# First attention: q and k split into a rounded part and a rest, scores in three fp32r passes

### What does this kernel compute?

```python
normed = x * rsqrt(mean(x * x, axis=-1) + EPS)          # x: layernorm of the residual stream
qkv = normed @ W_qkv.T + b_qkv                          # -> q, k, v: (8, 512, 16, 64)
scores = einsum('bqhd,bkhd->bhqk', q, k)
scores = where(causal_mask, -inf, scores)
attn = softmax(scores, axis=-2)                         # over q
z = einsum('bhqk,bkhd->bqhd', attn, v)
out = z.reshape(..., 1024) @ W_o.T + b_o
# around it: x + 0.5*moe(ln(x)); x + attn0(ln(x)); x + 0.5*moe(ln(x));
#            x + 0.5*ffn(ln(x)); x + attn1(ln(x)); x + 0.5*ffn(ln(x))
```

### Which lines change?

ScalarE writes the rounded part of q and of k (`part_hi`: PSUM plus bias, into an fp32r tile), and VectorE the rest (`part_lo`: PSUM plus bias minus the rounded part). Scores are k_hi·q_hi + k_hi·q_lo + k_lo·q_hi, with the two heads alternating inside each pass. k is projected in bank 7 and no longer in bank 4; the transposes of y and of the output move from bank 7 to bank 4. V groups stay in bank 7 and come before q's projection in TensorE's stream. In VectorE's stream `inverse`, `split_z` and the V bias move up behind the first mask. The one semaphore `misc` becomes `vb` and `xo`. The second attention, which used q2 and k2, takes other tiles that lie idle then.

```diff
-        q2 = [sb(f"q2_{i}", [P, S]) for i in range(2)]
-        k2 = [sb(f"k2_{i}", [P, S]) for i in range(2)]
+        q_hi, q_lo, k_hi, k_lo = ([sb(f"{n}{i}", [P, S], F32R) for i in range(2)] for n in ("q_hi", "q_lo", "k_hi", "k_lo"))
...
+        def part_hi(o, hi, p, c):
+            return nc.scalar.activation(hi[:, :], bank[o][:, :], ACT.Identity, bias=bqk[:, p, c:c + 1])
+
+        def part_lo(o, lo, hi, p, c):
+            return nc.vector.scalar_tensor_tensor(lo[:, :], bank[o][:, :], bqk[:, p, c:c + 1], hi[:, :].bitcast(F32),
+                                                  ALU.add, ALU.subtract)
...
             def project(T, g, c):
...
                 if c:
-                    pe.wait_ge(s["qe"], T.at(G0, g + 1))
+                    pe.wait_ge(s["kl"], T.at(G0, g))
                 else:
-                    pe.wait_ge(s["ke"], T.at(G0, g))
+                    pe.wait_ge(s["ql"], T.at(G0, g))
                 ws = slice(p * P, (p + 1) * P)
-                o = bank[4][:, :]
+                o = bank[7 if c else 4][:, :]
...
             def scores(T, g, i, first):
                 kt = KT[i]
                 if i == 0:
-                    pe.wait_ge(s["qe"], T.at(G0, g + 1))
-                    pe.wait_ge(s["ke"], T.at(G0, g + 1))
+                    pe.wait_ge(s["ql"], T.at(G0, g + 1))
+                    pe.wait_ge(s["kl"], T.at(G0, g + 1))
...
-                for h in range(2):
-                    nc.tensor.matmul(bank[(c + h) % 4][:, 0:S - kt * P], k2[g % 2][HALF[h], ks], q2[g % 2][HALF[h], qs],
-                                     start=True, stop=True).then_inc(s["s"], 1)
+                for k, q in ((k_hi, q_hi), (k_hi, q_lo), (k_lo, q_hi)):
+                    for h in range(2):
+                        last = nc.tensor.matmul(bank[(c + h) % 4][:, 0:S - kt * P], k[g % 2][HALF[h], ks], q[g % 2][HALF[h], qs],
+                                                start=k is k_hi and q is q_hi, stop=k is k_lo)
+                        if k is k_lo:
+                            last.then_inc(s["s"], 1)
...
                     scores(T, g, 0, first)
                     scores(T, g, 1, first)
 
-                    if more:
-                        project(T, g + 1, 0)
...
                     if group:
-                        v_group(T, *group, misc())
+                        v_group(T, *group, g)
+                    if more:
...
+                        project(T, g + 1, 0)
                     if g >= 2 or not first:
                         output(T, g - 2)
                     if more:
+                        pe.wait_ge(s["vb"], T.at(2 * VG, min(g + 5, 2 * VG) if last_turn else g + 5))
...
                         project(T, g + 1, 1)
...
                     mask_max(T, g, 0, 0)
+                    if g >= 1 or not first:
+                        inverse(T, g - 1)
                     if g >= 2 or not first:
                         split_z(T, g - 2, first)
-                    mask_max(T, g, 0, 1)
-                    mask_max(T, g, 1, 0)
-                    mask_max(T, g, 1, 1)
-
-                    if g >= 1 or not first:
-                        inverse(T, g - 1)
...
                     if group:
                         v_bias(T, *group)
+                    mask_max(T, g, 0, 1)
+                    mask_max(T, g, 1, 0)
+                    mask_max(T, g, 1, 1)
+                    if more:
+                        rest_q(T, g + 1)
...
-                    for i in (2, 3):
-                        for h in range(2):
-                            mask_max(T, g, i, h)
-
+                    mask_max(T, g, 2, 0)
+                    mask_max(T, g, 2, 1)
                     if more:
-                        bias_k(T, g + 1)
+                        rest_k(T, g + 1)
+                    mask_max(T, g, 3, 0)
+                    mask_max(T, g, 3, 1)
...
                     exponent(T, g, 0, 0, first)
                     if more:
-                        bias_q(T, g + 1)
+                        round_q(T, g + 1)
                     exponent(T, g, 0, 1, first)
                     exponent(T, g, 1, 0, first)
                     exponent(T, g, 1, 1, first)
+                    if more:
+                        round_k(T, g + 1)
...
-        a_q, a_k = [q2[i][:, :] for i in range(2)], [k2[i][:, :] for i in range(2)]
+        a_q, a_k = [tbuf[2][:, :], hbuf[2][:, :]], [w[:, :, :].rearrange("p a d -> p (a d)") for w in vscaled]
```

More of the change, by code:

```diff
@@ L628, in first_scalar @@
                 act.wait_ge(s["pq"], 1)
-                nc.scalar.activation(q2[0][:, :], bank[5][:, :], ACT.Identity, bias=bqk[:, 0, 0:1]).then_inc(s["qe"], 1)
+                part_hi(5, q_hi[0], 0, 0).then_inc(s["qh"], 1)
+            if g == G:
+                act.wait_ge(s["pk"], 1)
+                part_hi(7, k_hi[0], 0, 1).then_inc(s["kh"], 1)
         def first_vector(dve, host, T, g):
@@ L640, in first_vector @@
                 nc.vector.tensor_copy(bv[:, h * S:(h + 1) * S], bank[5][:, :]).then_inc(setup["bvc"], 1)
+            if g == CH + 15:
+                dve.wait_ge(s["qh"], 1)
+                part_lo(5, q_lo[0], q_hi[0], 0, 0).then_inc(s["ql"], 1)
             if g == G:
-                dve.wait_ge(s["pk"], 1)
-                nc.vector.tensor_scalar(k2[0][:, :], bank[7][:, :], bqk[:, 0, 1:2], None, ALU.add).then_inc(s["ke"], 1)
+                dve.wait_ge(s["kh"], 1)
+                part_lo(7, k_lo[0], k_hi[0], 0, 1).then_inc(s["kl"], 1)
         def moe_prepared(name, T, g):
@@ L865, in body @@
                         first_scalar(act, s, T, g)
+                if last and following(name) and following(name)[2] == "attn0":
+                    first_scalar(act, s, T, G)
                 if last:
@@ L1012, in macaron_kernel @@
         FAR = 3e38
-        MISC = 2 * (1 + VG)
-        MISC_0 = VG // 2 - 1
         def v_at(g, first, last_turn):
@@ L1026, in attn0_tensor, with transposes, v_group @@
             m1, M1 = M["moe1"][0], Turn(0, 2, M["moe1"][1])
-            def transposes(T, n, use):
+            def transposes(T, n, g):
                 pe.wait_ge(s["yn"], T.of(TPB, n + 1))
-                pe.wait_ge(s["misc"], use)
+                pe.wait_ge(s["ql"], T.at(G0, g + 2))
                 for t in range(TPB):
-                    last = nc.tensor.transpose(bank[7][:, t * P:(t + 1) * P], yn[:, t, :], ident[:, :])
+                    last = nc.tensor.transpose(bank[4][:, t * P:(t + 1) * P], yn[:, t, :], ident[:, :])
                 last.then_inc(s["yT"], 1)
-            def v_group(T, n, j, use, o=7):
+            def v_group(T, n, j, g, o=7):
                 t, half = j % TPB, j // TPB
@@ L1038, in v_group @@
                     pe.wait_ge(s["lo"], T.of(1, n + 1))
-                pe.wait_ge(s["misc"], use)
+                pe.wait_ge(s["kl"], T.at(G0, g + 1))
+                pe.wait_ge(s["vb"], max(0, T.of(VG, n, j) - 2) if o != 7 or j == 3 and g == 0 else T.of(VG, n, j))
                 ts, hs = slice(t * P, (t + 1) * P), slice(half * S, (half + 1) * S)
@@ L1094, in output, with out_transpose @@
                     .then_inc(s["o"], 1)
-            def out_transpose(T, n, use, split):
+            def out_transpose(T, n, q_used):
                 pe.wait_ge(s["oT"], T.at(2, n + 1))
-                pe.wait_ge(s["misc"], use)
-                pe.wait_ge(s["lo"], T.at(2, split))
+                pe.wait_ge(s["ql"], q_used)
                 for t in range(TPB):
-                    last = nc.tensor.transpose(bank[7][:, t * P:(t + 1) * P], oT[:, t * P:(t + 1) * P], ident[:, :])
+                    last = nc.tensor.transpose(bank[4][:, t * P:(t + 1) * P], oT[:, t * P:(t + 1) * P], ident[:, :])
                 last.then_inc(s["outT"], 1)
             def body(T, first, last_turn):
[L1105 to L1110, removed]
                 for g in range(G0):
@@ L1117, in body @@
                     scores(T, g, 1, first)
-                    if more:
-                        project(T, g + 1, 0)
                     if g == 0 and first:
                         for j in range(VG // 2):
-                            v_group(T, 0, j, max(0, j - 2), (7, 5, 6)[j % 3])
+                            v_group(T, 0, j, 0, (7, 5, 6)[j % 3])
                     if group:
-                        v_group(T, *group, misc())
+                        v_group(T, *group, g)
+                    if more:
+                        if g in (4, NPR + 4):
+                            pe.wait_ge(s["lo"], T.of(1, 2 if g == 4 else 3) if not (last_turn and g > 4) else NB)
+                        if g in (3, NPR + 3):
+                            pe.wait_ge(s["xo"], T.at(2, 0 if g == 3 else 1))
+                        project(T, g + 1, 0)
                     if g >= 2 or not first:
@@ L1128, in body @@
                     if more:
+                        pe.wait_ge(s["vb"], T.at(2 * VG, min(g + 5, 2 * VG) if last_turn else g + 5))
+                        if last_turn and g == NPR + 5:
```

(49 more changed lines are left out.)

### Where does the old version spend its time?

The page is one execution under the profiler, slowest core; times in us unless marked ns, Lnnn a source line. Parts: engine busy times, 40 slices in busy tenths (PEclk is TensorE's granted clock), DMA queues, the critical chain, the costliest instruction groups (busy, mean ns, idle before and its releaser), DMA issues.

```text
span 1322.6 us, 20826 instructions
## 1 busy us (share of the span) xinstructions
PE 1225.2 (93%) x5882; PEld 764.5 (58%) x5882; DVE 941.0 (71%) x2710; ACT 704.6 (53%) x1825; POOL 334.9 (25%) x391
## 2 busy tenths in 40 slices
PE   5999999999999999999999987999999788987687
PEld 4566666655555555555555544666666566765466
DVE  4566667566767676767677764677776897767896
ACT  3343444366666666666666663444455444557343
POOL 1000001011212121212121110121211687444776
PEclk8899999989999999999999998999999899989899
DMA  7322222000000000000000001222222000000001
GB/s 219 96 77 81 81 80 81 17 1 1 1 1 2 1 1 2 1 1 0 0 1 1 1 1 65 81 81 80 73 73 64 0 1 1 1 1 1 1 25 41
DMA packets 32521, 44.17 MB, mean 33 GB/s; under 512 B 4056, under 2 KB 14496, under 8 KB 32416
## 3 DMA queue, kind: packets, MB, share of 16 engines
q1 hardware_dynamic: 32416, 42.97, 10.8%
HBM read 40.60 MB, written 2.36 MB: 32 GB/s over the span
## 4 chain that ended last, share of the span: by engine, by line
PE 74%; DVE 8%; POOL 7%; issue 6%; SPq 2%; ACT 2%; DMA 0%; DVEq 0%; POOLq 0%; ACTq 0%
PE bank L947 17%; PE bank L1073 12%; PE bank L1082 9%; PE bank L931 5%; PE bank L933 4%; PE bank L932 4%; PE bank L1056 4%; POOL arena L280 3%; PE bank L1057 2%; PE bank L1058 2%; POOL arena L284 2%; DVE arena L282 1%; POOL bscale L1407 1%; PE bank L1091 1%; PE bank L1093 1%
## 5 line engine op out<-in xcount | busy, mean ns | idle before, releaser
L1302 ACT ACTIVATE arena<-bank,nmax 128x512 f32<-128x512 f32 (+3 forms) x512 | 264.0, 529 | 184.1 <-DVE nmax L1198 184.1
L1198 DVE CUSTOM_DVE_ANT_0 bank<-bank,mask_kq 128x512 f32<-128x512 f32 (+3 forms) x512 | 238.5, 517 | 138.7 <-PE bank L1073 138.4
L819 ACT ACTIVATE hbuf<-tbuf 128x512 f32<-128x512 f32 x256 | 161.1, 631 | 250.6 <-DVE tbuf L695 247.8
L695 DVE SCALAR_TENSOR_TENSOR tbuf<-bank,wb 128x512 f32<-128x512 f32 x256 | 175.1, 690 | 137.5 <-PE bank L933 124.9
L947 PE MATMUL bank<-hbuf,downT 128*128 128x512 f32 x512 | 264.1, 598 | 4.6 <-ACT hbuf L819 4.6
L1073 PE MATMUL bank<-q,k 64*128 64x512 f32 (+3 forms) x1024 | 173.9, 457 | 12.5 <-DVE k L1190 8.5
L931 PE MATMUL bank<-yT_hi,upT_hi 128*128 128x512 f32 x256 | 181.8, 710 | 1.2 <-DVE woT_lo L357 1.2
L1364 POOL TENSOR_TENSOR vscaled<-arena,rinv 128x512 f32<-128x512 f32 x64 | 66.7, 1043 | 429.6 <-DVE rinv L1209 429.6
L1082 PE MATMUL bank<-arena,vscaled 128*64 128x512 f32 (+3 forms) x1024 | 152.0, 439 | 0.3 <-issue 0.3
L1073 PEld LDWEIGHTS bank<-q,k 64*128 64x128 f32 x1024 | 90.7, 186 | 95.6 <-ACT arena L1302 46.9
L1082 PEld LDWEIGHTS bank<-arena,vscaled 128*64 128x64 f32 x1024 | 68.0, 136 | 87.8 <-issue 78.3
(11 more groups left out here) (192 smaller groups left out, 2149.8 us busy)
## 6 DMA issues: line engine op xcount, KB each, us to landing
wb<-w_scratch SPq DMA_DIRECT2D x128, 256.0 KB, 3.2
out_dram<-x_res SPq DMA_DIRECT2D x8, 256.0 KB, 2.3
arena<-in_L_attn_W_qkv_dram SPq DMA_DIRECT2D x3, 512.0 KB, 8.5
arena<-in_L_ffn_w_down_dram SPq DMA_DIRECT2D x1, 1024.0 KB, 9.5
arena<-in_L_attn_W_o_dram SPq DMA_DIRECT2D x1, 512.0 KB, 6.8
x_res<-in_L_attn_x_dram SPq DMA_DIRECT2D x1, 256.0 KB, 2.8
w_scratch<-wT SPq DMA_DIRECT2D x16, 16.0 KB, 1.4
arena<-in_L_ffn_w_down_dram SPq DMA_DIRECT2D x1, 176.0 KB, 2.9
```

The lines of the kernel that those rows point to most:

```text
L695: nc.vector.scalar_tensor_tensor(tbuf[g % 3][:, :], bank[g % 3][:, :], 0.0, wb[g // CPE % WBR][:, :], ALU.max, ALU.mult).then_inc(s["t"], 1)
L819: nc.scalar.activation(hbuf[g % 3][:, :], tbuf[g % 3][:, :], ACT.Square).then_inc(s["h"], 1)
L1198: nc.vector.tensor_tensor_reduce(bank[c % 4][:, 0:w], bank[c % 4][:, 0:w], mask_kq[:, 0:w], -1.0, FAR, ALU.add, ALU.min, nmax[g % 2][:, m: ...
L1302: nc.scalar.activation(prob[g % 2][:, h, ROWS[kt]:ROWS[kt + 1]], bank[c % 4][:, 0:S - kt * P], ACT.Exp, scale=-1.0, bias=nmax[g % 2][:, m: ...
```

### How long did it take before?

| what | value |
|---|---|
| median time of 3 runs | 1325.42 us (1321.21 to 1325.85) |
| time of the profiled execution | 1324.58 us |
| its span | 1322.6 us |
| TensorE busy | 1225.2 us (93%) |
| VectorE busy | 941.0 us (71%) |
| ScalarE busy | 704.6 us (53%) |
| score matmuls (L1073), first to last start | 256.1 to 792.3 us |
| score matmuls, busy | 173.9 us in 1024 instructions |
| 420 to 620 us: TensorE, VectorE, ScalarE busy | 194.45, 144.75, 131.53 us |
| granted TensorE clock, 420 to 620 us | 1.00 |

### Faster or slower?

New time over old: 1.006, so slower.

The changed kernel took 1330.28 us (1328.67 to 1332.8, 4 runs) against 1323.74 us (1321.21 to 1325.85, 4 runs) for the kernel before: a ratio of 1.006, 95% interval 1.0042 to 1.0078. It is a little slower, where 1303 us was forecast.

The account below looks back on a forecast made before the run. TensorE was taken to bound each first-attention step; of 0.9 us freed, 0.4 survives, 64 x 0.4 = 25 us, some lost where LayerNorm joins VectorE, nothing moving elsewhere, giving 1303 us, range 1278 to 1337.

Parts of the forecast that it names:

- three fp32r passes free up to 0.9 us of TensorE in a step: First attention's scores: fp32 at 2.63 us replaced by three passes at 1.73 us, removing up to 0.9 us per step.
- later masks would eat 0.5 us of that: V bias of 0.64 us before the second mask starts the last score tile about 0.4 us later; TensorE idles there.
- 8.40 us as today's step: One first-attention step, 501.92 to 510.32 us, with TensorE busy for all but a few tenths, taken as base.
- the gain of 0.4 us that was forecast: Each of 64 first-attention steps falls from 8.4 to near 8.0 us, 25 us in all, some lost beside LayerNorm.
- VectorE and ScalarE have room for the added passes: In an 8.4 us step each engine gains one pass of about 0.7 us, and both have room.
- the split of banks frees k's projection: Banks 4 and 7: k's projection stops waiting for ScalarE's q copy; the 0.34 us wait heading a step should shrink.
- the strongest way to slower: Mask, exponent and rest chain becomes the bound; each step grows 0.3 us, giving 1345 us; chance of slower overall 0.19.
- the row halves work side by side in fp32r too: Score passes: if both halves still run side by side, three passes cost 3 x 1280/512 x 0.23 = 1.73 us.

### Why was the prediction wrong?

The main cause of the measured outcome is the order of work that the change brings. The V bias and the inverse now stand, with the rest of z that was there before, between VectorE's first and second mask. So the exponent that frees the score banks comes later, and with it the third score tile. With this order alone put into the old kernel it took 1344.32 us, 1.61% more than the 1321.42 us of the kernel before in the same runs, about 21 us. Three kernels in a row split the change: the order alone stands at a ratio of 1.0161; with the new banks and the split of q and k, but fp32 scores, it is 1.0131; with the three passes as well, the whole change, 1.0060. So in this sequence the order costs about 21 us, banks and split give back about 4 (the intervals of those two ratios overlap slightly), and the passes 9.5. With the second mask moved back ahead of the inverse and the V bias, the changed kernel took 1319.83 us, level with the old one.

Point by point:

- The forecast said that three fp32r passes free up to 0.9 us of TensorE in a step. This is the term that was mis-sized. It took the fp32 scores at 2.63 us from the lengths of rows on the chain, and the passes at bare streaming, 1.73 us. From the start of the scores to the start of what follows, the fp32 scores of the kernel before take 1.28 + 1.28 = 2.56 us, and those of the changed kernel with fp32 scores put back 2.61 us. The passes take 1.19 + 1.24 = 2.43 us in the changed kernel, and 1.19 + 1.07 = 2.26 us at best, where the fourth tile does not wait for an exponent. So they free 0.13 to 0.35 us. In a pair of kernels whose V bias was cut short, the passes were worth 12.1 us or 0.19 us a step (1322.24 against 1310.11 us).
- It said that later masks would eat 0.5 us of that, with the fourth tile at 5.2 us into the step, its end at 5.65, attend 2.3 us and a step of 8.0 us. The mechanism was right and was judged too mild, since the passes were. The step measures 5.36 us (502.31 to 507.67), 5.90 us (to 508.21), 2.31 us of attend, 8.21 us in all. The first scores come only about 0.15 us earlier and not 0.3 (the first mask starts at 1.16 us against 1.31 us).
- It took 8.40 us as today's step, a poor base. The steps beside this one take 8.27 and 8.26 us, and about a quarter of all steps take 8.08 to 8.13 us. The base alone made 0.15 to 0.3 us of the gain of 0.4 us that was forecast.
- It said that VectorE and ScalarE have room for the added passes. For VectorE this was right: with both rests cut to 8 of 512 columns ordinary steps stayed at 8.21 us, and the kernel fell only from 1330.28 to 1324.99 us. For ScalarE no run tried it.
- It said that the split of banks frees k's projection. It did end the waits for ScalarE's q, but the projection of k now shares bank 7 with the V group. A V bias early delays the masks; a V bias late makes k's projection wait (TensorE idled 7.7 us there with the second mask moved back, 0.1 us in the changed kernel). With the mask moved back and that bias cut short in 48 of the 64 steps the kernel took 1310.11 us.
- It named as the strongest way to slower, at 1345 us, that the chain of mask, exponent and rest becomes the bound. The masks and exponents did, but the kernel lost 6.5 us and not 20, since the passes paid for a part. The rests were no part of the chain; the V bias was.
- It put nothing for two things. The 14 steps that hold transposes lost 3.7 us. In the two middle turns they take 0.31 us more than ordinary steps before, 0.37 us more with only the new order in the old kernel, and at least 0.58 us more in the changed kernel, with fp32 scores too. So most of the surplus came with the new banks or the split; which of them was not tried. And the two steps around the start of the loop's third turn take 3.1 us more than before.

That the row halves work side by side in fp32r too, as the forecast assumed, holds: in the changed kernel the second pair of 64x512 passes starts 0.34 us and the third 0.58 us after the first, 0.24 us a pair, and one 128x512 pass on the chain takes 0.23 us. The Trainium skill, page "TensorE: Matmul & The Clock Gate", section "Why this matters for your kernels", says that matmuls of few rows run concurrently if each lies in a row group of its own. The trace agrees, with 0.24 us for two.

### What carries over to other kernels?

Less work on the bound engine pays only if what frees its buffers comes earlier too. Write down for one step when each bank comes free, and check every piece of work that the change puts in front of that.

Price both sides of a swap in the same way, from the start of the work to the start of what follows, with the costs of starting in both, and take the base from the commonest step.

Where two results share a bank, the reader of the first sets the start of the second, and moving that reader only chooses who waits.

### What did the runs show of the hardware that was not expected?

- Short fp32r passes cost more than their columns here. In a step of the changed kernel the three 512-column pairs take 0.34, 0.24 and 0.23 us from start to next start. The three pairs of 128 columns begin at 503.12, 503.18 and 503.29 us and the next matmul at 503.50 us, 0.38 us for what would be 0.17 us at 0.23 us for 512 columns (an estimate, 3 x 128/512 x 0.23).
- At the start of the loop's third turn TensorE stood idle for 2.84 us and ScalarE for 2.34 us, released by nothing that the profile shows. The page of its profile lists 54 packets on the instruction queue q8, against 41 before. The longer step came in every kernel with three passes (10.03 to 11.12 us) and in the one with fp32 scores and the short V bias (10.91 us); their pages list 50 to 54 packets on q8. It did not come in the one with fp32 scores and the full V bias (8.45 us), nor in the two with the old banks (8.25 and 8.65 us); these list 41. So it goes with more packets on that queue in all eight kernels. What sets it was not tried and stays open; it is worth about 3 us of the 6.5.
- Ordinary steps of the kernel before take about 8.10 us in the first and last turn and 8.26 us in the two turns between, at a granted clock of 1.00 in both (340 to 384 and 678 to 735 us; 426 to 460 us). Why was not tried.
